# An own order of work for the nine attention-only steps of a convolution, attention and experts kernel

### What is the reference?

```python
# layer 0: group norm, deformable 3x3 convolution, batch norm, relu, residual
x = x + _L0_conv_ref(_gn(x), w_off, b_off, w_conv, gamma, beta)
# layer 1: windowed attention (window 64, shifted by 32, 8 heads of 32), then top-2 of 8 experts
t = _to_tokens(x)                                   # 4 images x 4096 tokens x 256
t = t + _L1_attn_ref(_ln_t(t), w_qkv, b_qkv, rel_pos, w_out, b_out)
t = t + _L1_ffn_ref(_ln_t(t), router_w, w1, b1, w2, b2)
x = _from_tokens(t, x)

# attention, per window of 64 tokens
q, k, v = xw @ w_qkv.T + b_qkv
probs = softmax(q @ k.T * scale + rel_pos + mask)
out = (probs @ v) @ w_out.T + b_out
# experts, per token
probs = softmax(tokens @ router_w.T); rw, re = top_k(probs, 2); rw = rw / rw.sum()
out = tokens + sum_e combine[:, e] * (gelu(tokens @ w1[e] + b1[e]) @ w2[e] + b2[e])
```

### What does the change do?

For steps with attention alone (0 to 8), each engine runs a function `attention_alone` of its own in place of the common step. On PE the keys come before the queries, turned x before the projection, and the values after it. On DVE both halves of the scores are shifted before either is divided, the first statistics of chunk i+2 come before the second norm, and the value copy and, in seven of these steps, the places of the routed tokens come after it. On ACT the order follows. On POOL the sum with `bo` comes before the sum of x, and in steps that start no image the scatters come before the first sum. `pt` and `ph` become one pair `pa`, which holds the keys of chunks 1 to 9 and turned x of chunks 2 to 10. The functions named in the new orders hold the same instructions as before, with the waits that the diff shows.

```diff
-        pt = ps("pt", [P, CHUNK])
-        ph = ps("ph", [P, CHUNK])
+        pa = ps("pa", [P, 2, CHUNK])
...
+        def key_bank(j):
+
+            return pa if 0 < j <= EXPERT_LAG else fa
+
+        def x_bank(j):
+
+            return pa if 1 < j <= EXPERT_LAG + 1 else fa
...
+                at_least(pool, first_ready, j - 1)
...
+            def add_first(i, par):
+                pool.wait_ge(n2_ready, i + 1)
+                at_least(pool, first_out, i * 16)
+                pool.tensor_tensor(first[:, :], res[:, par, :, :].rearrange("p u c -> p (u c)"),
+                                   tok[:, par, :, :].rearrange("p u c -> p (u c)"), ALU.add)\
+                    .then_inc(first_ready, 1)
+
+            def pad(i):
+                pool.wait_ge(padded, i // IMG_CHUNKS)
+                for e in range(E):
+                    pool.indirect_dma_start(slots, bass.IndirectOffsetOnAxis(pad_idx[:, e:e + 1], 0),
+                                            zero[:, :], None).then_inc(pads_out, 16)
+
+            def attention_alone(i, par):
+                new_image = starts_image(i)
+                add_bo(i + 1, 1 - par)
+                add_x(i + 2, par)
+                if new_image and has_routes(i):
+                    scatter(i - 1, 1 - par)
+                    pad(i)
+                inverse_root(1, i)
+                inverse_root(0, i + 2)
+                if not new_image:
+                    scatter(i - 1, 1 - par)
+                add_first(i, par)
...
+            def attention_alone(i, par):
+                relu(i + 2, par)
+                exp_scores(i, 0)
+                keep_normed(i + 1)
+                exp_scores(i, 1)
+                keep_k(i + 1)
+                keep_probs(i, 0)
+                if has_routes(i):
+                    exp_logits(i - 1)
+                keep_probs(i, 1)
+                keep_attended(i)
+                keep_x(i + 2)
+                keep_q(i + 1)
+                keep_second(i)
...
+            def attention_alone(i, par):
+                routes, new_image = has_routes(i), starts_image(i)
+                border.begin()
+                shift(i, 0)
+                if routes:
+                    take_logits(i - 1)
+                shift(i, 1)
+                divide(i, 0)
+                divide(i, 1)
+                keep_k(i + 1)
+                if routes:
+                    route(i - 1)
+                if routes and new_image:
+                    places(i - 1, 1 - par, (i - 1) // IMG_CHUNKS)
+                first_stats(i + 2)
+                if routes and new_image:
+                    tile_table((i - 1) // IMG_CHUNKS)
+                second_norm(i, par)
+                at_least(dve, scattered[par], i // 2 * SCATTER)
+                normalize(1, i, res[:, par, :, :], lambda u: tok[:, par, u, :], n2_ready)
+                if routes and not new_image:
+                    places(i - 1, 1 - par, (i - 1) // IMG_CHUNKS)
+                keep_v(i + 1)
+                first_norm(i + 2)
+                border.end()
...
-                at_least(pe, v_kept, j)
+                if x_bank(j) is fa:
+                    at_least(pe, v_kept, j)
+                else:
+                    pe.wait_ge(k_kept_act, j)
+                    pe.wait_ge(k_kept_dve, j)
                 for u in range(SUBS):
                     for h in range(HALVES):
                         at = (2 * (u % 2) + h) * P
-                        last = turn(fa[:, u // 2, at:at + P], xl[:, par, h, u * P:(u + 1) * P])
+                        last = turn(x_bank(j)[:, u // 2, at:at + P], xl[:, par, h, u * P:(u + 1) * P])
                 last.then_inc(x_turned, 1)
 
             def turn_normed(j):
                 pe.wait_ge(n1_ready, j + 1)
+                at_least(pe, v_kept, j)
                 for h in range(HALVES):
                     for u in range(SUBS):
                         last = turn(fa[:, h, u * P:(u + 1) * P], nrm[:, u, h * P:(h + 1) * P])
                 last.then_inc(n1_turned, 1)
 
-            def make_qk(first_n, ready):
+            def make_qk(first_n, bank, ready):
                 for n in (0, 1):
                     cols = slice((first_n + n) * P, (first_n + n + 1) * P)
                     for h in range(HALVES):
-                        last = pe.matmul(fa[:, n, :], wqk[:, h, cols], nrm_t[:, h, :],
+                        last = pe.matmul(bank[:, n, :], wqk[:, h, cols], nrm_t[:, h, :],
                                          start=(h == 0), stop=(h == HALVES - 1))
                 last.then_inc(ready, 1)
 
             def make_q(j):
                 pe.wait_ge(n1_kept, j + 1)
-                make_qk(0, q_ready)
+                make_qk(0, fa, q_ready)
 
             def make_k(j):
-                pe.wait_ge(q_kept, j + 1)
-                make_qk(2, k_ready)
+                if key_bank(j) is fa:
+                    pe.wait_ge(q_kept, j + 1)
+                else:
+                    pe.wait_ge(n1_kept, j + 1)
+                make_qk(2, key_bank(j), k_ready)
 
             def make_v(j):
-                pe.wait_ge(k_kept_act, j + 1)
-                pe.wait_ge(k_kept_dve, j + 1)
+                if key_bank(j) is fa:
+                    pe.wait_ge(k_kept_act, j + 1)
+                    pe.wait_ge(k_kept_dve, j + 1)
+                else:
+                    pe.wait_ge(q_kept, j + 1)
...
+            def attention_alone(i, par):
+                routes, new_image = has_routes(i), starts_image(i)
+                pe.wait_ge(k_kept_act, i + 1)
+                pe.wait_ge(k_kept_dve, i + 1)
+                at_least(pe, n2_kept, i)
+                score(i, 0)
+                turn_normed(i + 1)
+                pe.wait_ge(shifted, 2 * i + 1)
+                score(i, 1)
+                make_k(i + 1)
+                make_q(i + 1)
+                pe.wait_ge(shifted, 2 * i + 2)
+                turn_probs(i, 0)
+                pe.wait_ge(p_kept, i * SUBS + 2)
+                turn_probs(i, 1)
+                pe.wait_ge(p_kept, (i + 1) * SUBS)
+                pe.wait_ge(v_kept, i + 1)
+                mix_values(i)
+                if routes and new_image:
+                    count_before(i - 1)
+                turn_x(i + 2, par)
+                pe.wait_ge(att_kept, i + 1)
+                project(i)
+                make_v(i + 1)
+                if routes and not new_image:
+                    count_before(i - 1)
+                pe.wait_ge(n2_ready, i + 1)
+                turn_second(i, par)
+                pe.wait_ge(n2_kept, i + 1)
+                if routes:
+                    pe.wait_ge(ranks_read, i)
+                make_logits(i)
```

More of the change, by code:

```diff
@@ L885, in token_stage @@
         ga_all = ga[:, :, :].rearrange("p a n -> p (a n)")
+        pt, ph = pa[:, 0, :], pa[:, 1, :]
         weights_in = sem("c_weights_in")
@@ L1171, in _ @@
             inverse_root(0, 1)
+            def add_first(i, par):
[21 more added lines that the diff above has]
+                add_first(i, par)
             def step(i, par):
                 att, exp, com, m, c = stages(i)
+                if att and not exp:
+                    attention_alone(i, par)
+                    return
                 new_image = starts_image(i)
@@ L1241, in keep_x @@
                 at_least(act, bo_added, j)
-                act.activation(xt[:, :, :].rearrange("p u c -> p (u c)"), fa_all, ACT.Copy).then_inc(x_kept, 1)
+                act.activation(xt[:, :, :].rearrange("p u c -> p (u c)"),
+                               x_bank(j)[:, :, :].rearrange("p a n -> p (a n)"), ACT.Copy).then_inc(x_kept, 1)
             def keep_normed(j):
@@ L1258, in keep_k @@
                     rows = slice(HD * n, HD * (n + 1))
-                    last = act.activation(kdiag[rows, 0, n, :], fa[rows, 0, :], ACT.Identity, bias=bqk[rows, 2:3])
+                    last = act.activation(kdiag[rows, 0, n, :], key_bank(j)[rows, 0, :], ACT.Identity, bias=bqk[rows, 2:3])
                 last.then_inc(k_kept_act, 1)
@@ L1285, in _, with keep_attended, keep_second @@
             keep_x(1)
+            def keep_attended(i):
+                act.wait_ge(mixed_v, i + 1)
+                act.activation(att_t[:, :, :].rearrange("p h n -> p (h n)"), ga_all, ACT.Copy).then_inc(att_kept, 1)
+            def keep_second(i):
+                act.wait_ge(n2_turned, i + 1)
+                act.activation(tok_t[:, :, :].rearrange("p h n -> p (h n)"), ga_all, ACT.Copy).then_inc(n2_kept, 1)
+            def attention_alone(i, par):
[12 more added lines that the diff above has]
+                keep_second(i)
             def step(i, par):
                 att, exp, com, m, c = stages(i)
+                if att and not exp:
+                    attention_alone(i, par)
+                    return
                 front = att and has_front(i)
@@ L1333, in step @@
                 if att:
-                    act.wait_ge(mixed_v, i + 1)
```

(35 more changed lines are left out.)

### What does the profiler show before the change?

How to read it: one execution, slowest core, us unless ns; L and a number is a source line. 1 busy time by engine, 2 the same in 40 slices (tenths; PEclk the granted TensorE clock), 3 DMA queues, 4 the chain that set the end, 5 groups by cost and what they waited for, 6 DMA issues and landing times.

```text
span 3871.6 us, 70737 instructions
## 1 busy us (share of the span) xinstructions
PE 3260.6 (84%) x21394; PEld 2535.3 (65%) x21394; DVE 2936.8 (76%) x7338; ACT 1734.7 (45%) x3521; POOL 1985.8 (51%) x1974
## 2 busy tenths in 40 slices
PE   5899989998999888885777699998899989986772
PEld 2667667776777666663555577777677767775651
DVE  2988998999898999984777767776788878863223
ACT  2555545555565555552322244444444444542331
POOL 2666666666666677752344423332544554444226
PEclk9999999999999999997878799998999989998995
DMA  6999999999999999983111144444555566566775
GB/s 225 401 410 411 392 390 411 411 401 383 402 411 409 403 401 403 403 337 107 50 59 59 56 142 148 142 148 125 159 182 169 155 185 190 164 187 192 233 216 179
DMA packets 454653, 992.02 MB, mean 256 GB/s; under 512 B 76340, under 2 KB 253940, under 8 KB 453128
## 3 DMA queue, kind: packets, MB, share of 16 engines
q0 software_dynamic: 192000, 675.39, 45.2%
q1 hardware_dynamic: 262280, 312.11, 25.4%
HBM read 825.79 MB, written 161.52 MB: 255 GB/s over the span
## 4 chain that ended last, share of the span: by engine, by line
PE 23%; DVE 13%; issue 5%; ACT 4%; POOL 4%; SPq 3%; DMA 2%; ACTq 0%; DVEq 0%; POOLq 0%
PE ph L1724 4%; PE py L1733 3%; PE fa L1776 3%; PE ga L1893 2%; DVE prob L1557 2%; PE ga L1786 2%; PE ga L1707 2%; PE pf L1924 2%; PE ga L1880 2%; DVE ln_stats L1480 1%; POOL got L1185 1%; POOL slots L1144 1%; DVE prob L1550 1%; DVE top L1549 1%; DVE total L1555 1%
## 5 line engine op out<-in xcount | busy, mean ns | idle before, releaser
L351 POOL DMA_INDIRECT rows<-table,idx_all x1152 | 1100.9, 956 | 597.3 <-DVE mixed_sb L523 349.6
L684 PE MATMUL ps_conv<-sampled,weights 128*128 128x256 f32 x4608 | 1094.6, 381 | 0.0
L523 DVE SCALAR_TENSOR_TENSOR ps_acc<-rows,wts_all,ps_acc 128x256 f32<-128x256 f32 x2304 | 956.4, 483 | 137.0 <-ACT ps_acc L379 112.3
L684 PEld LDWEIGHTS ps_conv<-sampled,weights 128*128 128x128 f32 x4608 | 834.3, 191 | 90.4
L379 ACT ACTIVATE ps_acc<-rows,wts_all 128x256 f32<-128x256 f32 x1152 | 534.8, 476 | 616.1 <-DMA rows<-table,idx_all 447.9
L523 DVE SCALAR_TENSOR_TENSOR mixed_sb<-rows,wts_all,ps_acc 128x256 f32<-128x256 f32 x1152 | 499.0, 475 | 0.0
L671 PE MATMUL ps_turn<-ident,mixed_sb 128*128 128x128 f32 x2304 | 370.1, 283 | 152.3 <-DVE mixed_sb L523 147.8
L671 PEld LDWEIGHTS ps_turn<-ident,mixed_sb 128*128 128x128 f32 x2304 | 253.9, 141 | 342.8 <-DVE mixed_sb L523 295.3
L1156 POOL TENSOR_TENSOR ln_rs<-ln_var,c_power 128x4 f32<-128x4 f32 x64 | 65.8, 1028 | 684.1 <-DVE ln_var L1486 684.1
L1185 POOL DMA_INDIRECT got<-results,cidx x256 | 257.0, 1004 | 270.0 <-DVE acc L1670 175.4
L1733 PE MATMUL py<-w,hid_t 128*128 x1152 | 322.2, 404 | 83.9 <-DVE ys L1369 64.7
(11 more groups left out here) (187 smaller groups left out, 4481.1 us busy)
## 6 DMA issues: line engine op xcount, KB each, us to landing
w<-in_w SPq DMA_DIRECT2D x288, 256.0 KB, 3.3
xs<-slots SPq DMA_DIRECT2D x288, 128.0 KB, 2.4
results<-ys SPq DMA_DIRECT2D x288, 128.0 KB
table<-tok SPq DMA_DIRECT2D x68, 512.0 KB, 8.6
rows<-table,idx_all POOLq DMA_INDIRECT x1152, 11.8
raw<-in_x SPq DMA_DIRECT2D x8, 2048.0 KB, 11.2
conv_raw<-conv_sb SPq DMA_DIRECT2D x32, 512.0 KB, 7.9
firsts<-first SPq DMA_DIRECT2D x32, 512.0 KB
```

The lines of the kernel that those rows point to most:

```text
L351: pool.indirect_dma_start(rows[:, g % RING, :], None, tables[b], bass.IndirectOffsetOnAxis(idx_all[:, par, r, j, q, t:t + 1], 0))\
L523: ins = dve.scalar_tensor_tensor(mixed_sb[:, g % (2 * MIX), :] if corner == CORNERS - 1 else ps_acc[:, g % (2 * ACCS), :], rows[:, g % RIN ...
L684: last = pe.matmul(ps_conv[:, s % 2, m, :], weights[:, t, h, m * P:(m + 1) * P], sampled[:, pair % FILES, h, :], start=(t == 0 and h == 0 ...
```

### How fast was the old version?

| what | value |
|---|---|
| median of 3 runs | 3878.98 us (3875.95 to 3887.34) |
| the profiled execution, its own time | 3873.93 us |
| its span | 3871.6 us |
| PE busy / DVE busy / ACT busy / POOL busy, whole span | 84% / 76% / 45% / 51% |
| stretch 2050 to 2100 us: PE / DVE / ACT / POOL busy | 36.71 / 40.13 / 15.11 / 18.96 us of 50 |
| same stretch: granted PE clock, DMA share | 0.85, 0.17 |
| start of a step's first scores, in three steps one after the other | 1985.99, 2033.51, 2078.69 us |

### What was expected?

No engine is full; one chain alternating between PE and DVE bounds each step of attention alone. Terms 1.9 + 0.8 - 0.5 = 2.2 us a step over eight steps, about 17 us, give 3862 us, range 3840 to 3882.

### Faster or slower?

New time over old: 0.9897, so faster.

| what | before | after |
|---|---|---|
| median of 4 runs | 3881.11 us (3875.95 to 3887.34) | 3841.47 us (3837.12 to 3846.12) |
| ratio | | 0.9897, 95% interval 0.9878 to 0.9917 |
| the profiled execution, its own time / span | 3873.93 / 3871.6 us | 3837.12 / 3835.1 us |
| PE / DVE busy, whole span | 84% / 76% | 85% / 76% |

The kernel got 1.0% faster. The forecast was 17 us less and the time fell by 39.6 us. 3841.47 us is just inside the range, but the gain is more than twice the forecast.

A forecast was written before the change was run, and what follows sets the result against it.

The forecast's parts named there:

- Values out of the way: On PE between mixing and projection: moving the next chunk's values (3.55 us) behind the projection nets 1.5 to 2.3 us.
- The clock: PE's clock in the steps of attention alone: the forecast gave it no term in its sum.
- First statistics moved ahead: Between second variance and normalization: moving the statistics (1.90 us) ahead leaves only POOL's root of 1.04 us, gaining about 0.8.
- Both shifts ahead of both divisions: In DVE's softmax: saves two ACT waits of 1.12 us, adds waits for the second scores, net loss 0.5 us.
- Eight steps alike, the ninth without gain: Steps of attention alone: eight gain 2.2 us each, about 17 us; the ninth still ends on POOL's scatters and pads.
- The way to slower: POOL's first sum beside the softmax: stretched DVE operations add about 1.8 us a step, 3893 us; slower by over 0.3%: 0.09.

### Why was the prediction wrong in size?

The direction was right and the place was right: the chain from mixing to the residual sum. The forecast of 2.2 us a step and 17 us in all missed by more than a factor of two. The main cause of the 39.6 us is the move of the next chunk's values from between mixing and projection to behind the projection: with that alone undone (and one copy on ACT that goes with it), and the rest of the new order kept, the kernel took 3885.57 us, 1.0019 times the kernel before. Of the 5.8 us a step that this cost, 3.5 are the direct price between the softmax and the residual sum; the rest, in the softmax, is a collision of DVE with POOL and a slower PE. Without the move, the rest of the new order gained nothing in all. Step 0 has a large share: with the common order in step 0 alone the kernel took 13.6 us more than the changed one.

**Values out of the way, forecast 1.9 us a step.** This is the term that failed. From the end of the softmax to the residual sum a step took 13.5 us in the mean of steps 2 to 7 before and 9.5 us after, 4.0 us less. Two parts were missed.

- The single step whose rows carried the forecast was one of the short ones: 12.7 us in this part, where four of seven steps had 14.0. In such a long step of the kernel before the chain reads

```profile
2146.11 1.74 PE ga L1707 x8
...
2148.51 3.68 PE ga L1880 x64
2152.20 4.09 PE fa L1776 x64
2156.28 3.66 PE ga L1893 x16
```

- With PE's clock held up in both orders by unused turns (transposes of the identity into an idle bank, put into PE's gaps), the part took 12.0 us in the old order and 9.2 us in the new one. So the order is worth 2.9 us here without the clock, 1.0 more than forecast. The forecast let the turn of x cost PE 1.2 to 2.0 us, and it took 1.1. It also did not see that the values wait for ACT's copy of the keys. That wait was hidden behind slow mixing (3.5 us) in the step that was read, and comes out once mixing takes 2.1 us, as in the chain of the old order with unused turns:

```profile
2078.39 0.69 ACT kdiag L1259
...
2079.12 3.77 PE fa L1776 x64
2082.89 3.66 PE ga L1901 x16
```

**The clock, put at nothing in the forecast.** Before, PE idled 4.3 us ahead of the turn of the second norm and the granted clock of steps 2 to 7 was 0.80; the new order puts the values into that gap and the clock was 0.85. From the end of the softmax to the residual sum, where DVE and POOL do not stretch each other, 4.0 us a step were saved, and 2.9 us with the clock held up in both orders; so about 1.1 us a step came with the clock there. For the whole step the same comparison gives 5.1 us (46.8 to 41.7) against 3.6 us (42.2 to 38.7), but the difference can't be put to the clock: in the softmax, operations of DVE that meet POOL cost 1.6 and 1.5 us a step without the unused turns, 0.3 us with them in the old order and 2.4 us with them in the new one. How much the clock gave in the whole step therefore stays open. Unused turns alone, in the old order, gave 21.5 us (3857.99 us, granted clock 0.95): 2.4 GHz for nearly all the time in place of a mix with 1.2 GHz, and 1.3 us a step less of such meetings. The Trainium skill, TensorE: Matmul & The Clock Gate, Part 1, says that "the default state is throttled, and activity releases the throttle"; the runs agree, as the clock rose from 0.80 to 0.95 by activity alone. The changed kernel still has part of this gain ahead of it: with unused turns in the new order it took 3820.63 us.

**First statistics moved ahead, forecast 0.8 us.** Right: the part from the residual sum to the normalized tokens went from 6.8 to 6.0 us.

**Both shifts ahead of both divisions, forecast 0.5 us lost.** Right in kind, too small in size. The forecast's own figures give 0.7: waits of 1.8 and 1.1 us in place of two of 1.12. The waits came out close, at 1.71 and 1.02 us. But with the old order put back the softmax took 24.3 us in its short steps against 25.8 in most steps of the changed kernel, so the loss was up to 1.5 us; about 0.5 of it is that POOL stretches a subtraction to 1.49 and a product to 1.85 us. A faster turn of the second norm ahead of the scores (1.09 us for 1.97) paid for most of it, and the whole softmax part went from 26.5 to 26.2 us. Putting this order back did not make the kernel faster: it took 3859.46 us, and in three steps of its trace DVE and POOL collide twice.

**Eight steps alike, the ninth without gain.** The ninth is right (61.1 to 62.4 us). But the first is not like the others. It gained 10.1 us in the trace, 1.4 of them already at the first values (1785.67 against 1787.04 us), in code that both kernels share. With only step 0 in the common order, the kernel took 3855.05 us, 13.6 us more than the changed one. In the chain after, the second scores of step 0 come straight after the first half of the softmax, and the next chunk's keys and queries follow them:

```profile
1800.58 1.30 DVE prob L1603 x2
...
1804.55 3.73 PE ga L1882 x16
1808.28 4.17 PE pa L1848 x8
1812.45 3.43 PE fa L1848 x8
...
1822.54 3.73 PE ga L1929 x16
```

Before, the second scores of step 0 began at 1813.62 us, behind the queries, and the projection at 1831.02 us instead of 1822.54. Another 2.0 us came from POOL, which now adds `bo` ahead of its sum of x: that sum no longer runs beside the normalization that leads into step 0. Before, then after:

```profile
1801.47 2.34 POOL L1137 TENSOR_TENSOR xl<-xl,yl 128x1024 f32<-128x1024 f32 x1
1801.53 3.40 DVE L1491 TENSOR_SCALAR nrm<-xt,ln_mv,ln_rs 128x256 f32<-128x256 f32 x4 [1.13 <-POOL ln_rs L1156]
```

```profile
1799.17 1.38 DVE L1547 TENSOR_SCALAR nrm<-xt,ln_mv,ln_rs 128x256 f32<-128x256 f32 x4 [1.13 <-POOL ln_rs L1164]
```

With step 0 in the common order the normalization took 3.39 us again.

**The way to slower, POOL's first sum beside the softmax.** The forecast put it at three or four DVE operations longer by 1.2 to 1.7 us each, which less the 2.2 us saved gives 1.4 to 4.6 us a step; its 1.8 us, and so 3893 us, is near the low end. The collision is real, but one step of the changed kernel paid it (3.68 us for a subtraction of 1.22 us); two others paid 2.53 and 3.21 us for a product beside POOL's sum of x. The product of 1.97 us in the mean that the forecast saw was already one: 2.94 us in most steps, beside POOL's sum of x. With the first sum back ahead of the scatters the kernel took 3844.73 us, no measurable difference, so the scatters' new place is not what made it faster. With the values put back the softmax took 28.4 us in each of steps 2 to 7, against 25.8 in most steps of the changed kernel, 2.6 us more: 1.5 by the collision (one subtraction of 3.63 us in place of smaller stretches) and 0.9 by the turn of the second norm, again at 1.97 us behind 4.42 us of idle PE. That is why this one move cost 5.8 us a step and not 3.5.

Added up, in the traces: 10.1 us in step 0, 36.6 us in steps 1 to 7 and 1.3 us lost in step 8 make 45.4 us; 2.0 us of it went in steps 9 and 10 and 7.7 us in steps 27 to 31 of this pair of executions, and the spans differ by 36.5 us. The medians differ by 39.6 us.

### What carries over to other kernels?

Where two engines hand a chain back and forth, ask of each piece in it whether the next engine needs it, and put what nobody waits for into the gap behind the hand-over; on PE that also keeps the clock up. Price a repeated step by the mean of all its instances, not by one, and price the first instance by itself. Before trusting that a small reordering costs what its rows say, look at what it pushes onto another engine's work: here a delay of a few us made a DVE operation meet a POOL operation in each step and added 1.5 us to it.

### What did the runs show of the hardware?

- Unused transposes on PE made an otherwise unchanged kernel 0.5% faster. They are matmuls in transpose mode, and they hold the clock up too: 26 in a row ahead of the turn of the second norm ran at a granted clock of 1.00 (2088.95 to 2092.00 us), where PE idled 4.29 us before and the turn behind that ran at 0.50. 64 matmuls of mixing took 3.5 to 3.7 us in most steps of the kernel before (granted clock 0.55 in one of them, 2054.50 to 2057.98 us) and 2.1 us with PE's gaps filled (granted clock 1.00).
- A DVE subtraction with both inputs in SBUF took 1.22 us alone and 3.6 to 4.1 us when a POOL addition of 2.35 us began beside it: it ended 1.1 us after the POOL operation. The Trainium skill, SBUF — State Buffer, section "SBUF: two separate sides", calls the port pair of the two engines an exclusive lock that is held for a whole instruction; the size agrees. It also gives the lock to whichever starts first. Here the rows put DVE's start 0.19 to 0.23 us ahead of POOL's (2080.98 and 2081.17 us with the values put back, 1883.10 and 1883.33 us in the changed kernel), and DVE still waited; it waited even when 0.69 us ahead (1939.70 us, 4.12 us long, with step 0 in the common order). When 0.81 us ahead it kept its 1.22 us, and POOL's addition took 2.65 us (1926.21 and 1927.02 us in the changed kernel). In all four a POOL scatter was under way when DVE started. By these rows the recorded start does not tell who gets it; what does was not tried.
- The same meeting comes back step after step: with the values put back it stood in each of steps 2 to 7, and with the old softmax order put back three steps of about 40 us were followed by three of about 47.6 us with the same code in one execution, at a granted clock of 0.87 and 0.76, and that kernel's time ranged from 3830 to 3870 us.
- A DVE normalization of four operations, each with one large SBUF input, took 1.38 us alone and 3.40 us beside a POOL addition of 2.34 us that was recorded as starting 0.06 us earlier.
